# An adaLN layer on eight cores: banks for the last unit's output projections, x updated in two parts, and a new order of calls

## The chip, the cores and the metric

The kernel runs on the 8 cores of one Trainium2 chip. Each core computes one of the 8 sequences by itself, and no core waits for another. The metric is the device time in microseconds of the slowest core. A core has five engines that take their instructions in order and meet through semaphores: TensorE (PE), VectorE (DVE), ScalarE (ACT), GpSimd (POOL) and SyncE (SP), which issues DMA transfers.

## What is computed

One layer on x of 8 x 256 x 256 (sequence, token, feature), with six modulation vectors from `silu(c) @ wmod`:

```python
h = _layernorm(x) * (1 + ca) + sa
x = x + ga * attention(h)
h = _layernorm(x) * (1 + cb) + sb
x = x + gb * ffn(h)
```

Attention is a gated delta rule: 16 key heads of 128, each with 2 value heads of 128. Keys, queries and values are projected from h, go through a causal convolution of 4 taps, keys are normalised, and then per value head a state is updated from token to token:

```python
qkv = causal_conv(h @ W_qkv.T); z = h @ W_z.T
Sk = k_t @ state
state = state * d_t + outer(k_t, (v_t - Sk) * b_t)
o = q_t @ state
y = (rmsnorm(o) * norm_w * silu(z)) @ W_out.T
```

The second half is a mixture of 16 experts (4 of them for each token) with a shared expert.

## The kernel before

The kernel has two phases, `attention_phase` and `experts_phase`, with a barrier of all engines between them. The change lies in the first, which takes about 306 of 379 us; the second is left as it is.

**Tiling.** The 16 heads are taken in 8 units of 2 heads (`n` is the unit). The 256 tokens are two chunks of 128 (`c`, or `g` in the inverse). Within a chunk the recurrence is solved at once: a triangular system per value head (4 per unit and chunk) is inverted in fp16 by doubling (blocks of 2, 4, 8, 16, 32, 64: `level` forms a product on TensorE, VectorE masks it into N; `update` multiplies again, ScalarE takes the bank into XZ), and used in `solve(n, i, c)`, refined twice by `residual(n, i, c)`, which multiplies in fp32. Then come the state at the chunk's end (`state`), its reads for the second chunk (`read_state`, KS and QS, VectorE's `right_sides`), `outputs`, the RMS scale (`output_squares` on ScalarE, then `normalise_outputs` on GpSimd: a power and a multiplication into On), `turn_outputs` (transposes of On), `gate_outputs` (VectorE, into gated) and `project_outputs(n, c, b)`, which adds into the sum `yacc` in PSUM bank 0 over all units.

**Kinds of TensorE's calls.** `project(n, step, b)` multiplies in fp32r, with weights split in a high part (ScalarE, `split_high`) and a low part (GpSimd, `split_low`): six matmuls a head. `level`, `update`, `solve`, `start_inverse`, `spread_decay` and the fillers (`keep_busy(times, bank)`, 512 columns of zeros) are fp16 or bf16. All others (`turn`, `turn_outputs`, `gram`, `residual`, `outputs`, `state`, `read_state`, `project_outputs`, `modulate`, `spread_gates`) are full fp32.

**Order.** Each engine's calls are written out by hand, one line for each: a first part for units 0 to 2, a loop in which up to five units overlap, and a last part. In TensorE's loop at L753, one turn has calls of units i - 4 to i. What one engine has to another goes through seven rotating PSUM banks (`BANK_ORDER`): each use has a number, `fills` and `empties` count up, `wait_free` waits until the use before it in the bank is emptied. `LAST_USES` (L68) gives the order of the last uses of bank P1 by hand.

**SyncE** loads weights of a unit when its buffer is emptied. For its last step it waits until KS, Ot0 and Ot1 of unit 5 are emptied, loads the rest of the modulation weights (`wmod_rest`, 1 MB, L336), and then four tiles of expert weights when the projections of unit 7 are emptied. `modulate` and `spread_gates` read `wmod_rest`; the gates of x come from `spread_gates` through VectorE's `take_gates` (five operations, L1700 to L1707).

**The end of the phase.** VectorE waits until all output projections are done and then does six operations:

```python
for c in range(CHUNKS):
    xadd = yacc[c] * gates          # L1998
    x[c] = x[c] + xadd              # L2000
    bn_stats(stats2[c], x[c])       # L2002
```

## Time and profile before

| | us |
|---|---|
| median of 3 runs (lowest, highest) | 381.45 (381.07, 381.47) |
| the profiled execution | 381.1 |
| its span, slowest core | 379.3 |
| spans of the 8 cores | 377.8 to 379.3 |
| attention phase, from the span's start | 0 to 306.4 |
| of it: start-up to the second half of unit 1's q projection | 0 to 47.6 |
| of it: one turn of TensorE's loop (units 3 to 5) | 32.2 |
| of it: from the last unit's first solve | 274.5 to 306.4 |
| experts phase | 306.4 to 379.3 |

The profile is of one execution on the slowest core, core 2. Times in it count from the span's start. Rows of the timeline give the start, the busy time, the engine, the line, the operation, the output and inputs by name, shapes and the count of instructions that were merged; in brackets stands idle time before it and what ended it. Matmuls overlap in these rows, so what one costs is read from its start to the next one's start.

### The profile page before, as it was taken

The page shows a single profiled execution, that of the slowest core. Times are in us where ns is not written, and L with a number is a line of the kernel's source. Part 1 is how long each engine was busy: PE and PEld are TensorE (multiplying, and loading weights), DVE is VectorE, ACT ScalarE, POOL GpSimd, SP SyncE. Part 2 cuts the span into 40 slices and gives each one's busy share as a digit, 9 for nine tenths or more (in the row PEclk, how much of TensorE's full clock was granted, in tenths as well). Part 3 has the DMA queues.
Part 4 walks back from the last instruction along what each step waited for, and adds up shares of the span by engine and source line. Part 5 has one row for each costly group of instructions (what it writes and reads, how often), then busy time and mean ns, then how long its engine had stood idle before and what let it go on. Part 6 is the DMA issues. An engine that isn't in the chain of part 4 may idle for free. (4 is left out here: it accounts for less than half of the span.)

```text
span 379.3 us, 9271 instructions; the slowest of 8 cores (377.8 to 379.3 us)
## 1 busy us (share of the span) xinstructions
PE 357.5 (94%) x3424; PEld 314.8 (83%) x3424; DVE 290.1 (76%) x619; ACT 262.5 (69%) x702; POOL 210.7 (56%) x188
## 2 busy tenths in 40 slices
PE   6977899999999999999999999999999889999995
PEld 4555768889899989999999999998778747999894
DVE  3589978989888997897898889787333667667765
ACT  3663776897888779868877887885835144576563
POOL 0248835549636917935862895390120355799753
PEclk9799999999999999999999999999999999999999
DMA  7970320500310340070052018104610059700000
GB/s 192 307 243 3 88 84 0 167 4 4 113 58 2 83 142 3 2 225 2 0 153 75 2 53 230 33 2 136 200 39 18 0 132 286 250 1 2 0 3 28
DMA packets 9548, 31.90 MB, mean 84 GB/s; under 512 B 2016, under 2 KB 2752, under 8 KB 8352
## 3 DMA queue, kind: packets, MB, share of 16 engines
q1 hardware_dynamic: 9216, 30.79, 27.3%
q8 instruction: 28, 0.46, 0.5%
q10 hardware_dynamic: 288, 0.52, 0.4%
q14 instruction: 16, 0.13, 0.1%
HBM read 31.05 MB, written 0.26 MB: 83 GB/s over the span
## 5 line engine op out<-in xcount | busy, mean ns | idle before, releaser
L1374 POOL TENSOR_TENSOR Wl<-W,Wh 128x512 fp32r<-128x512 f32 x48 | 61.6, 1288 | 63.9 <-ACT Wh L971 50.1
L401 PE MATMUL ps<-hh,Wh 128*128 128x256 f32 x192 | 56.9, 318 | 3.2 <-DVE PT L1559 0.9
L1026 ACT ACTIVATE XZ<-ps 128x512 f16<-128x512 f32 x80 | 45.1, 601 | 12.4 <-PE ps L478 12.1
L402 PE MATMUL ps<-hh,Wl 128*128 128x256 f32 x192 | 50.0, 282 | 0.0
L1382 POOL TENSOR_TENSOR U<-Araw,ident 128x512 f16<-128x512 f32 (+1 forms) x32 | 41.3, 1299 | 14.6 <-DVE Araw L1551 13.8
L1509 DVE SCALAR_TENSOR_TENSOR rawv<-ps,W,rawv 128x255 f32<-128x255 f32 (+2 forms) x96 | 41.7, 475 | 4.7 <-ACT rawv L977 4.0
L1578 DVE TENSOR_TENSOR N<-ps,mlev 128x256 f16<-128x256 f32 x96 | 37.8, 417 | 6.9 <-PE ps L465 6.5
L401 PEld LDWEIGHTS ps<-hh,Wh 128*128 128x128 f32 x192 | 36.6, 190 | 6.8 <-issue 5.0
L406 PE MATMUL ps<-hl,Wh 128*128 128x256 f32 x192 | 38.4, 281 | 0.0
L402 PEld LDWEIGHTS ps<-hh,Wl 128*128 128x128 f32 x192 | 36.8, 192 | 0.1
L1396 POOL TENSOR_TENSOR oscale<-omean,half 128x4 f32<-128x4 f32 x16 | 17.1, 1069 | 35.4 <-ACT omean L1066 35.4
L971 ACT ACTIVATE Wh<-W 128x512 fp32r<-128x512 f32 x45 | 28.7, 637 | 9.9 <-PE ps L406 9.9
L451 PE MATMUL ps<-Y,U 128*128 128x128 f32 x256 | 35.2, 280 | 0.3 <-issue 0.2
L1034 ACT ACTIVATE Y<-ps 128x512 f32<-128x512 f32 x48 | 28.7, 598 | 8.5 <-PE ps L496 6.3
L542 PE MATMUL ps<-WO,gated 128*128 128x256 f32 x128 | 33.6, 389 | 0.8 <-DVE gated L1621 0.8
L451 PEld LDWEIGHTS ps<-Y,U 128*128 128x128 f32 x256 | 31.5, 191 | 1.5 <-issue 1.1
L406 PEld LDWEIGHTS ps<-hl,Wh 128*128 128x128 f32 x192 | 29.7, 190 | 0.0
L2131 PE MATMUL ps_ffn<-hh,Fh 128*128 128x256 f32 x96 | 26.0, 292 | 0.6 <-ACT hh L2244 0.6
L478 PE MATMUL ps<-XZ,N 128*128 128x64 f16 x384 | 26.2, 193 | 0.0
L542 PEld LDWEIGHTS ps<-WO,gated 128*128 128x128 f32 x128 | 22.3, 190 | 3.5 <-DVE gated L1621 1.5
L2132 PE MATMUL ps_ffn<-hh,Fl 128*128 128x256 f32 x96 | 25.0, 282 | 0.0
L1530 DVE TENSOR_TENSOR_SCAN E<-ps,diagb 128x512 f32<-128x512 f32 x16 | 19.5, 1221 | 6.6 <-PE ps L432 6.5
(218 smaller groups left out, 1016.3 us busy)
## 6 DMA issues: line engine op xcount, KB each, us to landing
W<-in_wh SPq DMA_DIRECT2D x7, 1552.0 KB, 8.2
F_rest<-in_fw SPq DMA_DIRECT2D x16, 384.0 KB, 11.7
WO<-in_wo SPq DMA_DIRECT2D x8, 512.0 KB, 3.8
W<-in_fw SPq DMA_DIRECT2D x8, 384.0 KB, 6.6
N<-in_ident SPq DMA_DIRECT2D x6, 256.0 KB, 10.1
W<-in_wh SPq DMA_DIRECT2D x1, 1280.0 KB, 9.3
late<-in_wmod_rest SPq DMA_DIRECT2D x1, 1024.0 KB, 8.4
esel<-in_esel SPq DMA_DIRECT2D x1, 528.0 KB, 9.3
```

The lines of the kernel that those rows point to most:

```text
L401: pe.matmul(out, Wh[s][:, b, h, :], k.hh[:, h, :], start=(h == 0), stop=False)
L402: pe.matmul(out, Wl[s][:, b, h, :], k.hh[:, h, :], start=False, stop=False)
L406: last = pe.matmul(out, Wh[s][:, b, h, :], k.hl[:, h, :], start=False, stop=(h == KH - 1))
L451: last = pe.matmul(bank(step)[:, q * P:(q + 1) * P], left(q), right(q), start=True, stop=True)
L542: last = pe.matmul(yacc[:, c, :], gated[:, c, q * P:(q + 1) * P], of(WO, n)[:, b, v, :], start=False, stop=True, skip_group_check=True)
L971: act.activation(Wh[s][:], projection_weights(n, step), ACT.Copy).then_inc(high_done[s], 1)
L1026: ins = act.activation(both, bank(step).rearrange("p (w j b) -> p w j b", w=2, b=b), ACT.Copy)
L1034: empties(act.activation(Y[:, 4 * c:4 * c + 4, :].rearrange("p q n -> p (q n)"), bank(step), ACT.Copy), step)
L1374: pool.tensor_tensor(Wl[s][:], projection_weights(n, step), Wh[s][:].bitcast(fp32), ALU.subtract) \
L1382: pool.tensor_tensor(out[:, 4 * c:4 * c + 4, :], Araw[:, c].rearrange("p b v t -> p (b v) t"), k.ident[:].unsqueeze(1).broadcast_to([P, 4, ...
L1509: last = dve.scalar_tensor_tensor(out[:, b, back:T], src[:, b, 0:T - back], tap(n, step, back, b), out[:, b, back:T], ALU.mult, ALU.add)
L1578: empties(dve.tensor_tensor(half(N[b][:], b, g, 0), columns(bank(step)[:, 0:256], b), mask, ALU.mult), step)
```

## The change

- `LAST_USES` for bank P1 takes unit 6's uses too: S of unit 6 now stands ahead of Ot1 of unit 5.
- The output projections of unit 7 go to `y_last`, the two banks of Xt0 and Xt1, and start their sum there; `yacc` is complete with unit 6.
- `normalise_outputs` of unit 7 keeps only its power on GpSimd; the multiplication is VectorE's `scale_last_outputs`.
- x is updated in two parts: `add_earlier(c)` with `yacc`, two operations for each chunk; `add_last(c)` with `y_last[c]`, two operations and the statistics. `xadd` lies in E instead of On.
- `take_gates` stands ahead of `right_sides(7)`; `spread_gates` and `modulate` are placed anew.
- The calls of all four engines stand in a new order, within the first part, the loop and the last part. TensorE's fillers change in number: 5 for 3 and 13 for 9 in start-up, 7 more behind the turned keys, none in the last unit's inverse, 7 for 12 at the end.

The diff, cut to TensorE's loop, its end, and the edits that are no reordering; the other engines' lists and TensorE's first part are reordered in the same manner. Of VectorE the end of its list stands. Line numbers behind @@ are those of the files.

```diff
@@ -67,7 +67,8 @@
 }
 LAST_USES = {
     "P1": [
-        ("S", 7), ("Ot1", 6), ("QS", 7), ("PY0", 7), ("PY1", 7), ("Ot0", 7), ("Ot1", 7),
+        ("S", 6), ("Ot1", 5), ("QS", 6), ("PY0", 6), ("PY1", 6), ("Ot0", 6), ("S", 7), ("Ot1", 6), ("QS", 7),
+        ("PY0", 7), ("PY1", 7), ("Ot0", 7), ("Ot1", 7),
     ],
 }
 USES = {b: len(steps) * UNITS for b, steps in BANK_ORDER.items()}
@@ -172,7 +173,7 @@
         omean = sb("omean", [P, 8])
         oscale = sb("oscale", [P, 8])
         On = sb("On", [P, 8, P])
-        xadd = On[:, 0:4, :].rearrange("p (c h) n -> p c (h n)", c=CHUNKS)
+        xadd = E[:, 0].rearrange("p c b t -> p c (b t)")
         gated = sb("gated", [P, CHUNKS, PER_UNIT * VPH * P])
 
 
@@ -202,6 +203,7 @@
         ps_mod = [bank("Xt0")[:, 0:2], bank("S")[:, 0:2]]
         x_turned = [bank("Xt1")[:, 0:T], bank("Y0_0")[:, 0:T]]
         assert BANK_ORDER["A0"][0] == "k" and BANK_ORDER["A1"][0] == "dec0"
+        y_last = [bank(f"Xt{c}")[:, 0:HID] for c in range(CHUNKS)]
         mod2 = bank("k")[:, 0:4]
         gate_rows = bank("dec0").rearrange("p (w n) -> p w n", w=2)
 
@@ -537,10 +539,13 @@
                 if n == 0:
                     pe.wait_ge(y_zeroed, 1)
                 pe.wait_ge(of(wo_loaded, n), 16 * (n // 2 + 1))
+                if n == UNITS - 1 and b == 0:
+                    wait_free(pe, f"Xt{c}", UNITS)
                 for v in range(VPH):
                     q = 2 * b + v
-                    last = pe.matmul(yacc[:, c, :], gated[:, c, q * P:(q + 1) * P], of(WO, n)[:, b, v, :],
-                                     start=False, stop=True, skip_group_check=True)
+                    last = pe.matmul(yacc[:, c, :] if n < UNITS - 1 else y_last[c], gated[:, c, q * P:(q + 1) * P],
+                                     of(WO, n)[:, b, v, :], start=(n == UNITS - 1 and q == 0),
+                                     stop=True, skip_group_check=True)
                 if b == PER_UNIT - 1:
                     last.then_inc(projected[c], 1)
 
@@ -579,17 +584,17 @@
             modulate_first(0)
             modulate_first(1)
             turn_x()
-            keep_busy(3, "k", 0)
+            keep_busy(5, "k", 0)
             project_decays()
             project(0, "k", 0)
             project(0, "k", 1)
-            keep_busy(9, "q", 0)
+            keep_busy(13, "q", 0)
             project(0, "q", 0)
             project(0, "q", 1)
-            keep_busy(4, "res1_0", 0)
-            turn(0, "Kt")
             turn_decays()
             keep_busy(6, "res1_0", 0)
...
             for i in range(4, 8):
                 project(i - 1, "q", 1)
+                read_state(i - 3, "KS")
+                level(i - 2, 16, 0)
                 update(i - 2, 8, 1)
-                read_state(i - 3, "KS")
+                read_state(i - 3, "QS")
                 project_outputs(i - 4, 0, 1)
-                level(i - 2, 16, 0)
                 level(i - 2, 16, 1)
-                read_state(i - 3, "QS")
+                update(i - 2, 16, 0)
+                solve(i - 3, 0, 1)
                 turn(i - 1, "Kt")
-                solve(i - 3, 0, 1)
+                project_outputs(i - 4, 1, 0)
+                residual(i - 3, 1, 1)
                 update(i - 2, 16, 1)
-                project_outputs(i - 4, 1, 0)
-                update(i - 2, 16, 0)
-                residual(i - 3, 1, 1)
+                level(i - 2, 32, 0)
                 project(i - 1, "z0", 0)
+                project(i - 1, "z0", 1)
+                turn(i - 1, "Kback")
+                update(i - 2, 32, 0)
+                solve(i - 3, 1, 1)
                 level(i - 2, 32, 1)
-                project(i - 1, "z0", 1)
-                level(i - 2, 32, 0)
+                spread_decay(i - 1, 1)
                 outputs(i - 3, 0)
-                turn(i - 1, "Kback")
-                spread_decay(i - 1, 1)
-                solve(i - 3, 1, 1)
-                update(i - 2, 32, 0)
-                update(i - 2, 32, 1)
                 gram(i - 1, 0)
                 residual(i - 3, 2, 1)
+                level(i - 2, 64, 0)
+                update(i - 2, 32, 1)
+                gram(i - 1, 1)
                 level(i - 2, 64, 1)
-                gram(i - 1, 1)
+                solve(i - 3, 2, 1)
                 project(i - 1, "v0", 0)
                 project(i - 1, "v0", 1)
-                level(i - 2, 64, 0)
-                solve(i - 3, 2, 1)
+                project(i - 1, "z1", 0)
                 update(i - 2, 64, 1)
-                project(i - 1, "z1", 0)
                 update(i - 2, 64, 0)
                 project(i - 1, "z1", 1)
+                outputs(i - 3, 1)
                 solve(i - 2, 0, 0)
-                outputs(i - 3, 1)
                 start_inverse(i - 1, 0)
                 start_inverse(i - 1, 1)
                 project(i - 1, "v1", 0)
+                project(i - 1, "v1", 1)
                 residual(i - 2, 1, 0)
+                level(i - 1, 2, 0)
                 level(i - 1, 2, 1)
-                level(i - 1, 2, 0)
-                project(i - 1, "v1", 1)
                 turn(i - 1, "V0t")
                 project_outputs(i - 4, 1, 1)
+                solve(i - 2, 1, 0)
                 update(i - 1, 2, 1)
-                solve(i - 2, 1, 0)
+                update(i - 1, 2, 0)
                 project(i, "k", 0)
-                update(i - 1, 2, 0)
                 residual(i - 2, 2, 0)
                 turn_outputs(i - 3, 0)
+                turn(i - 1, "V1t")
+                level(i - 1, 4, 1)
                 level(i - 1, 4, 0)
-                level(i - 1, 4, 1)
-                turn(i - 1, "V1t")
                 solve(i - 2, 2, 0)
                 project(i, "k", 1)
                 turn_outputs(i - 3, 1)
+                update(i - 1, 4, 0)
                 spread_decay(i, 0)
-                update(i - 1, 4, 0)
                 update(i - 1, 4, 1)
                 project_outputs(i - 3, 0, 0)
                 level(i - 1, 8, 0)
                 state(i - 2)
                 level(i - 1, 8, 1)
+                update(i - 1, 8, 0)
                 project(i, "q", 0)
-                update(i - 1, 8, 0)
-
+
+            project(7, "q", 1)
...
             solve(6, 2, 0)
+            update(7, 4, 0)
+            update(7, 4, 1)
+            state(6)
+            project_outputs(4, 1, 1)
+            level(7, 8, 1)
+            level(7, 8, 0)
             turn_outputs(5, 1)
-            project_outputs(4, 1, 1)
-            update(7, 4, 1)
-            update(7, 4, 0)
...
             residual(6, 2, 1)
+            spread_gates(0, 0)
+            level(7, 64, 0)
             level(7, 64, 1)
...
-            update(7, 64, 0)
             project_outputs(5, 0, 0)
             solve(7, 0, 0)
             outputs(6, 1)
             residual(7, 1, 0)
             project_outputs(5, 0, 1)
             solve(7, 1, 0)
+            spread_gates(0, 1)
+            residual(7, 2, 0)
             turn_outputs(6, 0)
-            keep_busy(1, "res2_0", 7)
-            residual(7, 2, 0)
+            spread_gates(1, 0)
+            solve(7, 2, 0)
+            spread_gates(1, 1)
+            modulate(0, 0)
+            modulate(0, 1)
+            state(7)
             project_outputs(5, 1, 0)
-            solve(7, 2, 0)
+            read_state(7, "KS")
             project_outputs(5, 1, 1)
-            state(7)
+            turn_outputs(6, 1)
             modulate(1, 0)
-            keep_busy(2, "KS", 7)
-            read_state(7, "KS")
-            spread_gates(0, 0)
-            turn_outputs(6, 1)
             modulate(1, 1)
-            spread_gates(0, 1)
-            modulate(2, 0)
-            modulate(2, 1)
             solve(7, 0, 1)
             read_state(7, "QS")
             residual(7, 1, 1)
-            project_outputs(6, 1, 0)
+            project_outputs(6, 0, 0)
             solve(7, 1, 1)
             outputs(7, 0)
             residual(7, 2, 1)
-            spread_gates(1, 0)
-            spread_gates(1, 1)
+            project_outputs(6, 0, 1)
             solve(7, 2, 1)
-            project_outputs(6, 0, 0)
+            modulate(2, 0)
+            modulate(2, 1)
             outputs(7, 1)
-            project_outputs(6, 0, 1)
+            project_outputs(6, 1, 0)
             turn_outputs(7, 0)
             modulate(3, 0)
             project_outputs(6, 1, 1)
+            modulate(3, 1)
             project_outputs(7, 0, 0)
+            turn_outputs(7, 1)
             project_outputs(7, 0, 1)
-            modulate(3, 1)
-            turn_outputs(7, 1)
             keep_busy(3)
             project_outputs(7, 1, 0)
             project_outputs(7, 1, 1)
-            keep_busy(12)
+            keep_busy(7)
...
@@ -1395,6 +1397,8 @@
                 pool.wait_ge(o_meaned[c], n + 1)
                 pool.tensor_tensor(oscale[:, 4 * c:4 * c + 4], omean[:, 4 * c:4 * c + 4], k.half[:, 0:4], ALU.pow) \
                     .then_inc(o_scaled[c], 1)
+                if n == UNITS - 1:
+                    return
                 if n:
                     wait_filled(pool, f"Ot{c}", n - 1)
                 pool.wait_ge(o_scaled[c], n + 1)
...
@@ -1612,6 +1616,30 @@
                 empties(dve.tensor_tensor(O[:, 4:8, :].rearrange("p q n -> p (q n)"), bank("PY1"),
                                           DQS[:].rearrange("p q n -> p (q n)"), ALU.add), "PY1")
 
+            def scale_last_outputs(c):
+                wait_filled(dve, f"Ot{c}", UNITS - 2)
+                dve.wait_ge(o_scaled[c], UNITS)
+                dve.tensor_tensor(On[:, 4 * c:4 * c + 4, :], O[:, 4 * c:4 * c + 4, :],
+                                  oscale[:, 4 * c:4 * c + 4].unsqueeze(2).broadcast_to([P, 4, P]),
+                                  ALU.mult).then_inc(o_normed[c], 1)
+
+            def add_earlier(c):
+                dve.wait_ge(gate_step, 5)
+                for other in range(CHUNKS):
+                    dve.wait_ge(projected[other], UNITS - 1)
+                dve.tensor_tensor(xadd[:, c, :], yacc[:, c, :], k.gates[:, 0, :], ALU.mult).then_inc(x_step, 1)
+                dve.wait_ge(x_step, 2 * c + 1)
+                dve.tensor_tensor(k.x[:, c, :], k.x[:, c, :], xadd[:, c, :], ALU.add).then_inc(x_step, 1)
+
+            def add_last(c):
+                dve.wait_ge(projected[c], UNITS)
+                dve.wait_ge(x_step, 2 * CHUNKS)
+                dve.tensor_tensor(xadd[:, c, :], y_last[c], k.gates[:, 0, :], ALU.mult).then_inc(x_step, 1)
+                dve.wait_ge(x_step, 2 * CHUNKS + 2 * c + 1)
+                dve.tensor_tensor(k.x[:, c, :], k.x[:, c, :], xadd[:, c, :], ALU.add).then_inc(x_step, 1)
+                dve.wait_ge(x_step, 2 * CHUNKS + 2 * c + 2)
+                dve.bn_stats(k.stats2[:, c, :], k.x[:, c, :]).then_inc(k.stats2_done, 1)
+
             def gate_outputs(n, c):
                 if n == 0:
                     dve.wait_ge(nw_in, 16)
...
             level(7, 64, 1)
-            level(7, 64, 0)
+            take_residual(7, 1, 0)
             second_outputs(6)
-            take_residual(7, 1, 0)
+            take_residual(7, 2, 0)
             gate_outputs(6, 0)
-            take_residual(7, 2, 0)
             decay_solution(7)
+            take_gates()
             right_sides(7)
             gate_outputs(6, 1)
             take_residual(7, 1, 1)
             take_residual(7, 2, 1)
             second_outputs(7)
+            scale_last_outputs(0)
             gate_outputs(7, 0)
-            take_gates()
+            scale_last_outputs(1)
+            take_modulation()
             gate_outputs(7, 1)
-            take_modulation()
-
-            dve.wait_ge(gate_step, 5)
-            for c in range(CHUNKS):
-                dve.wait_ge(projected[c], UNITS)
-            for c in range(CHUNKS):
-                dve.tensor_tensor(xadd[:, c, :], yacc[:, c, :], k.gates[:, 0, :], ALU.mult).then_inc(x_step, 1)
-                dve.wait_ge(x_step, 2 * c + 1)
-                dve.tensor_tensor(k.x[:, c, :], k.x[:, c, :], xadd[:, c, :], ALU.add).then_inc(x_step, 1)
-                dve.wait_ge(x_step, 2 * c + 2)
-                dve.bn_stats(k.stats2[:, c, :], k.x[:, c, :]).then_inc(k.stats2_done, 1)
+            add_earlier(0)
+            add_earlier(1)
+            add_last(0)
+            add_last(1)
```

## Rows read from the trace of the kernel before

**Rows 1.** The page's first part: busy us, share of the span and instructions of each engine.
```profile
PE 357.5 (94%) x3424; PEld 314.8 (83%) x3424; DVE 290.1 (76%) x619; ACT 262.5 (69%) x702; POOL 210.7 (56%) x188
```

**Rows 2.** The table by stretch: window, its length, PE, PEld, DVE, ACT, POOL busy, clock, DMA.
```profile
104.49:136.72 32.23, 32.23 (x359) 30.29 (x355) 28.81 (x63) 26.07 (x74) 18.56 (x16) 1.00 0.25 78
```

**Rows 3.** The timeline of TensorE at a projection: start us, busy us, engine, line, operation, count.
```profile
63.49 0.30 PE L465 MATMUL ps<-XZ,U 128*128 128x64 f16 x4
63.62 0.36 PE L401 MATMUL ps<-hh,Wh 128*128 128x256 f32 x1
63.82 0.28 PE L402 MATMUL ps<-hh,Wl 128*128 128x256 f32 x1
63.94 0.28 PE L401 MATMUL ps<-hh,Wh 128*128 128x256 f32 x1
```

**Rows 4.** The timeline of TensorE: a residual; an update and output projections from either side.
```profile
64.54 1.13 PE L451 MATMUL ps<-Y,U 128*128 128x128 f32 x8
65.51 0.60 PE L420 MATMUL ps<-ident,rawv 128*128 128x128 f32 x4
...
256.77 0.28 PE L475 MATMUL ps<-N,XZ 128*128 128x64 f16 x4
...
257.01 1.11 PE L542 MATMUL ps<-WO,gated 128*128 128x256 f32 x4
257.95 0.40 PE L465 MATMUL ps<-XZ,U 128*128 128x64 f16 x8
...
258.42 0.61 PE L531 MATMUL ps<-ident,On 128*128 128x128 f32 x4
258.86 1.03 PE L542 MATMUL ps<-WO,gated 128*128 128x256 f32 x4
259.73 0.28 PE L475 MATMUL ps<-N,XZ 128*128 128x64 f16 x4
```

**Rows 5.** The timeline of TensorE: the state product of unit 6, with its wait.
```profile
260.89 1.10 PE L509 MATMUL ps<-EY,Ktok 128*128 128x256 f32 x4 [0.29 <-DVE gated L1621]
```

**Rows 6.** SyncE's load of the late weights (timeline), its us to landing (page), its first reader.
```profile
260.86 0.35 SPq L336 DMA_DIRECT2D late<-in_wmod_rest  x1
...
late<-in_wmod_rest SPq DMA_DIRECT2D x1, 1024.0 KB, 8.4
...
271.95 0.58 PE L561 MATMUL ps<-scT,late 128*128 128x1 f32 x4
```

**Rows 7.** The timelines of VectorE, GpSimd and TensorE: right sides and outputs of the last unit.
```profile
284.75 1.13 DVE L1602 SCALAR_TENSOR_TENSOR R<-ps,tokw,V 128x128 f32<-128x128 f32 x4 [3.04 <-PE ps L517]
...
297.13 0.68 DVE L1700 COPY gates<-ps 128x512 f32<-128x512 f32 x1
...
300.86 0.74 DVE L1621 SCALAR_TENSOR_TENSOR gated<-ps,nw,silz 128x512 f32<-128x512 f32 x1
...
303.79 0.42 DVE L1998 TENSOR_TENSOR On<-ps,gates 128x256 f32<-128x256 f32 x1 [2.05 <-PE ps L542]
...
305.95 0.43 DVE L2002 BATCH_NORM_STATS2 ln_stats<-x 128x6 f32<-128x256 f32 x1
...
298.43 1.04 POOL L1401 TENSOR_TENSOR On<-O,oscale 128x512 f32<-128x512 f32 x1
...
299.53 0.66 PE L531 MATMUL ps<-ident,On 128*128 128x128 f32 x4
...
301.66 1.99 PE L542 MATMUL ps<-WO,gated 128*128 128x256 f32 x8 [0.83 <-DVE gated L1621]
```

**Rows 8.** The timeline of TensorE in start-up: fillers and the decays' projection.
```profile
10.37 1.49 PE L361 MATMUL ps<-zeros 128*128 128x512 f16 x3
11.78 1.97 PE L388 MATMUL ps<-hT,wab 128*64 128x256 f32 x4
```

**Rows 9.** The timeline: the transposes of unit 7's keys (Kt) and back (Kback).
```profile
237.63 0.61 PE L420 MATMUL ps<-ident,rawk 128*128 128x128 f32 x4
...
241.63 0.63 PE L420 MATMUL ps<-ident,Ktok 128*128 128x128 f32 x4
```

468 lines of the change are left out of this document (232 added, 236 removed).

## The prediction, made before the result was known

> **What bounds the kernel now.** I read the page's busy shares first: TensorE is busy 94% of the span and every other engine has slack [rows 1]. Next the table by stretch: one turn of the long loop takes 32.23 us, TensorE's busy time is the whole of it, and VectorE has 3.4 us of slack, ScalarE 6.2, at the full clock [rows 2]; the two turns behind it read 32.22 and 32.23. So from unit 3 to the middle of unit 7 the time is the sum of TensorE's own steps, from start to start. Before that (start-up) and behind it (the last unit's inverse, its outputs and the update of x) it is a chain through the other engines, and there I go through the timeline.
>
> **What a change of kind costs.** TensorE runs three kinds of calls: half precision (levels, updates, solves, spread decays, fillers), the split projections (fp32r) and full fp32. I read starts, not busy times, because matmuls overlap. The first matmul of a projection behind a level holds the engine 0.20 us (63.62 to 63.82), the next one 0.12 (to 63.94) [rows 3]. An output projection entered from an update takes 0.94 us (257.01 to 257.95), the same call entered from another fp32 call 0.87 (258.86 to 259.73) [rows 4]. So the price lies on the entry from half precision: 0.07 to 0.08 us for a projection or an fp32 product; for a transpose no pair of rows shows it, and I bound it by 0.
>
> **Counting the entries.** I wrote the calls out in order from the code of both versions. Entries from half precision fall from 169 to 128 in the whole phase; in one turn of the loop from 21 to 14 (into projections 9 to 7, into fp32 products 11 to 5, into transposes 1 to 2). From the second half of unit 2's q projection (73.5 us) to the start of the last unit's solve (274.5 us) they fall from 129 to 91, 38 fewer, and there TensorE is the bound but for the last 14 us. Take 0.05 each: some are entries into transposes, and before the change two per turn went straight from fp32 to a projection, which are pairs that had been cheap already. 38 x 0.05 = **-1.9 us** (ends: 38 x 0 = 0 and 38 x 0.08 = -3.0). That is 0.35 us a turn: 32.23 would become 31.9.
> A rule of the Trainium skill speaks against this term. "TensorE: Matmul & The Clock Gate", section "Back-to-back issue gap", gives the spacing of matmuls by the columns alone, 256 of them about 109 ns at the full clock, whatever came before. Inside a run of one kind the trace agrees (0.12 us); at the entry from half precision it doesn't (0.20) [rows 3]. By that rule this term would be 0.
>
> **The last unit's inverse.** Before, state of unit 6 must wait until VectorE has gated the second half of unit 5's outputs, because that half stands ahead of it in bank P1: 0.29 us shown as idle [rows 5]. The new list for P1 puts S and then Ot1 of unit 5, so this wait goes; so do the three fillers in this stretch (512 columns each, 3 x 2 x 0.12 = 0.7 us of work, by the 0.12 for 256 columns [rows 3]), which mostly filled waits. What is late next is the inverse itself, level by level through VectorE and ScalarE. I take **-0.4 us** (ends 0 and -1.2).
> The price of it: the gating of Ot1 of unit 5 comes some 3 us later within this stretch, and SyncE holds the load of the late modulation weights behind it. It was issued at 260.86 and took 8.4 us, so it was there at 269.3, and its first reader came at 271.95 [rows 6]. It now lands near 272 on the old time scale, and the first spread of the gates stands ahead of the last level. Behind the waiting TensorE would be both last levels and with them the solve. The four tiles of expert weights now also leave later and not on top of this load. I take **+0.1 us** (ends 0 and +0.9).
>
> **The last outputs.** Three edits.
> (1) The gates chain on VectorE, 3.73 us from 297.13 to 300.86 [rows 7], moves from behind the last gating but one to a place ahead of right_sides(7). VectorE was idle there for 3.04 us before 284.75 [rows 7], so it sticks out by 3.73 - 3.04 = 0.7 us, and behind it wait the right sides, and then the whole second half of the last unit, where every step waits for the one before: **+0.7 us** (ends 0.5 and 0.9).
> (2) Scaling the last outputs moves from GpSimd (1.04 us) to VectorE (0.68 for an operation of 512 columns) [rows 7]: **-0.4 us** (ends 0 and -0.5; it adds no wait, as VectorE is idle then).
> (3) The update of x. Before, from the start of the last transposes at 299.53: the gating waits for the gates and starts at 300.86, the projections start at 301.66, and six operations on x follow from 303.79 to 305.95 + 0.43 = 306.38 [rows 7]. That is 6.85 us. After: transposes to their end 0.66, gating to 1.4, the four operations on the earlier sum 4 x 0.45 = 1.8 to 3.2 (0.45 from one to the next, as 303.79 to 305.95 is five of them less the shorter step behind the statistics), add_last(0) 1.25 to 4.45, add_last(1) 1.35 to 5.8. TensorE meanwhile does transposes 0.44, project_outputs(7, 0, 1) 0.94, three fillers 0.7, two projections 1.87, done at 4.0 with the semaphore at 4.2: before 4.45, so it is no longer late, and the bound there is VectorE. 5.8 - 6.85 = **-1.05 us** (ends -0.7 and -1.4). The banks of their own cost TensorE nothing: the waits on Xt0 and Xt1 are for banks that were emptied in the inverse, and x keeps its sum.
> Together -0.75 us. The fillers at the end fall from 12 to 7; they end ahead of VectorE's last step in both, so 0.
>
> **Start-up.** Three fillers run from 10.37 to 11.78, ahead of the decays' projection and the first k projection [rows 8], 0.47 us each, twice what they take later; now five. Two more are 0.9 us on this core, where the engine came to the projection almost without a wait; on a core whose x came early they fill a wait. I take **+0.5 us** (ends 0 and 0.9). The 13 fillers for 9 behind the k projection end before the low part of q is there (9 end near 17.7, the projection starts at 18.5), so 0. The order of ScalarE and GpSimd in unit 0 changes the low part of z1 and the key scale by about 0.3 us each way, beside chains that end later: 0.
>
> **Sum.** -1.9 - 0.4 + 0.1 - 0.75 + 0.5 = -2.45 us. The profiled execution took 381.1 us for a span of 379.3, so 381.1 - 2.45 = 378.65. It lies 0.35 below the median of the runs (381.45), and I set the forecast against the median: **379.0 us**. Its own range is 377.3 to 380.6.
>
> **Rivals.**
> *Kinds are free to change* (the change doesn't do what it says): the entry only shows a pipeline that fills while it would have filled anyway, so the first term is 0. For it: the extra is a start to start distance of one instruction. Against it: whole output projections are longer by 0.07. Time: 379.0 + 1.9 = 380.9, the same within what a measurement of this kernel can tell, 0.2% or 0.76 us. Chance 0.13.
> *A tight chain in the loop takes the place of the kinds* (slower): the new order puts fewer steps between the transposes of the keys, Kt, and those back, Kback. The chain between them, ScalarE's squares, a floor on VectorE, the power on GpSimd, the scaling on VectorE, took from 237.63 to 241.63, 4.0 us [rows 9]. TensorE's work from Kt to Kback is now the transposes 0.44, an output projection 0.94, a residual 0.97 (64.54 to 65.51), an update 0.24 (256.77 to 257.01) [rows 4], a level 0.13 and a whole projection 12 x 0.12 + 0.08 = 1.5 [rows 3], 4.2 us; a solve, an update, a level and an outputs product that stood between have gone elsewhere. Two tenths of slack are left, and key_scale stands on GpSimd among low parts and other operations that take 1.0 us or more (1.04 for 512 columns [rows 7]). From 0.35 us a turn on the wait eats what the entries give, from 0.6 on, over the loop's four turns, the whole gain. With one such operation ahead of the key scale each time a turn waits 1.04 - 0.2 = 0.84, four turns 3.4, and the time is 379.0 + 3.4 = 382.4. For it: three in-order queues lie on that chain, each with other work that was moved. Against it: VectorE's slack of 3.4 us a turn [rows 2]. Chance 0.13.
> *Start-up and tail give it back*: the fillers cost 0.9, the gates' load 0.9, the gates chain 0.9, and the wait that went was worth nothing. That is 0.4 + 0.8 + 0.2 + 0.4 = 1.8 above the forecast less the 0.6 that units 0 to 2 may give by a better order (their waits sum to over 3 us): 380.2, still faster by 0.3%. Chance 0.12.
>
> **How the numbers follow.** Forecast 0.62; it lies faster by over 0.2% (under 380.7) in all its range. Faster: 0.62 + 0.11 of the third rival, 0.73; same (380.7 to 382.2): the first rival and the edges, 0.15; slower: 0.12. The range takes the forecast's own and the first and third rivals, and one side of the loop's wait: 376.8 (all ends of the entries, the inverse and x on the good side) to 381.8.
>
> **What would show it.** In the profile after: a turn of the loop at 31.9 us with TensorE busy throughout (right), or over 32.2 with idle time ahead of the Kback transposes (second rival); first matmuls of projections as long as before but fewer of them; no idle time ahead of the state product of unit 6; whether the first spread of gates waits for the load; VectorE's right sides right behind the gates chain, about 0.7 us late; from the last transposes to the last statistics 5.8 us; the first k projection later by up to 0.9 us. The forecast is wrong if turns are not shorter, since that term is most of it.

## The result, and the profile after

The changed kernel takes 376.88 us (median of 4 runs, 376.4 to 377.2) against 381.35 (381.07 to 381.47) for the kernel before on the same chip: ratio 0.988, 95% interval [0.987, 0.989], 4.5 us faster. The forecast was 379.0 (2.4 us faster) with a range of 376.8 to 381.8: the direction held, the size was little more than half of what came, and the time lies at the very edge of the range. The profiled execution took 376.4 us for a span of 374.6. Of all executions below one, of the variant with three fillers, took 418.1 us, with half of the chip's cores at a granted clock of 0.81 to 0.84; it is left out of that variant's numbers.

Busy time, share of the span and instructions of each engine, on the page of the changed kernel (slowest core, core 4):

```profile
PE 355.9 (95%) x3426; PEld 313.3 (84%) x3426; DVE 294.8 (79%) x625; ACT 260.6 (70%) x702; POOL 209.2 (56%) x186
```

TensorE is still the one that is full, as in [rows 1]. The table by stretch has the turns of the loop, from one start of `project(i - 1, "q", 1)` to the next, and as its last row the stretch ahead of the loop:

```profile
core 4: us, PE busy (x) PEld busy (x) DVE busy (x) ACT busy (x) POOL busy (x), PEclk, DMA share, GB/s
105.36:136.91 31.55, 31.55 (x358) 29.84 (x355) 28.77 (x63) 26.28 (x75) 21.10 (x18) 1.00 0.24 81
136.91:168.62 31.71, 31.67 (x355) 29.85 (x353) 27.75 (x61) 25.84 (x74) 19.69 (x17) 1.00 0.20 63
168.62:200.07 31.45, 31.45 (x354) 29.74 (x353) 27.73 (x61) 25.83 (x74) 19.67 (x17) 1.00 0.21 68
200.07:232.06 31.99, 31.70 (x355) 29.81 (x354) 28.31 (x60) 26.01 (x74) 18.61 (x16) 1.00 0.23 68
73.63:105.36 31.73, 30.68 (x354) 28.09 (x352) 28.95 (x60) 26.29 (x76) 18.87 (x16) 1.00 0.16 55
```

A turn of 32.23 us [rows 2] became 31.45 to 31.71 in the first three; the fourth is 31.99, with a wait of 0.46 behind `solve(i - 2, 0, 0)`, and was 33.08, but then with one more `read_state` in it.

The turn of 31.45 is the one without a wait, and it can be laid call by call beside the turn of 32.23 (a call's time is from its start to the next one's). Ten calls that were entered from half precision and no longer are become 0.06 to 0.09 shorter each: `project` of q, z0, z1 and v1 (one half each), `read_state` KS, `project_outputs(i - 4, 1, 0)`, both `outputs`, `gram(i - 1, 0)` and `residual(i - 2, 2, 0)`, together 0.76. The pair `gram(i - 1, 1)` and `project(i - 1, "v0", 0)` is 0.09 longer, and the other calls together are 0.10 shorter. That is the whole of the 0.78.

The stretch ahead of the loop is the one that lost: 31.73 us with TensorE busy for 30.68, where before it took 30.96 (73.53 to 104.49). By stretches, cut where both kernels start the same call (before on core 2, after on core 4; the forecast's term for entries is spread over the stretches by their count):

| from, to | before | after | difference | forecast |
|---|---|---|---|---|
| span's start, `project(2, "q", 1)` | 73.53 | 73.63 | +0.10 | +0.5 |
| to `project(3, "q", 1)` | 30.96 | 31.73 | +0.77 | -0.15 |
| to `solve(7, 0, 0)`: loop and inverse of unit 7 | 170.03 | 165.96 | -4.07 | -2.05 |
| to the last transposes | 25.01 | 24.80 | -0.21 | +0.3 |
| to the first matmul of the experts | 7.18 | 6.06 | -1.12 | -1.05 |

The sum is -4.53, and the experts phase is 0.2 shorter. The third row is where most of the miss lies. From the second row on, the eight cores of each of the two profiles agree within 0.2 us in each row. Only the start-up differs from core to core, by 1.3 us before and 1.9 after; core 2 before had a granted clock of 0.50 to 0.88 from 8 to 16 us and core 4 after 1.00, and core 4 against core 4, both at 1.00, makes the first row +0.38.

TensorE's timeline of the changed kernel, beside [rows 4] and [rows 5]: entries, the state of unit 6 and the tail:

```profile
196.92 1.11 PE L546 MATMUL ps<-WO,gated 128*128 128x256 f32 x4
197.86 0.28 PE L467 MATMUL ps<-XZ,U 128*128 128x64 f16 x4
...
257.55 1.13 PE L511 MATMUL ps<-EY,Ktok 128*128 128x256 f32 x4
258.51 1.03 PE L546 MATMUL ps<-WO,gated 128*128 128x256 f32 x4
259.38 0.40 PE L467 MATMUL ps<-XZ,U 128*128 128x64 f16 x8
...
268.58 0.70 PE L577 MATMUL ps<-late,scT 128*128 128x256 f32 x2
...
296.12 0.66 PE L533 MATMUL ps<-ident,On 128*128 128x128 f32 x4
...
298.12 1.89 PE L546 MATMUL ps<-WO,gated 128*128 128x256 f32 x8
...
302.18 0.59 PE L2192 MATMUL ps_ffn<-N,ident 128*128 128x512 f16 x2 [0.65 <-PEq L120]
```

An output projection entered from half precision takes 0.94 (196.92 to 197.86) and from fp32 0.87 (258.51 to 259.38), as before: the price has not changed, only how often it is paid. `state(6)` at 257.55 has no wait. VectorE in the tail, beside [rows 7]:

```profile
279.84 0.42 DVE L1731 TENSOR_SCALAR diagb<-gates 128x512 f32<-128x512 f32 x1
280.30 0.43 DVE L1733 TENSOR_SCALAR diagb<-diagb 128x512 f32<-128x512 f32 x1
280.76 0.69 DVE L1735 SCALAR_TENSOR_TENSOR gates<-diagb 128x512 f32<-128x512 f32 x1
281.64 1.13 DVE L1606 SCALAR_TENSOR_TENSOR R<-ps,tokw,V 128x128 f32<-128x128 f32 x4 [0.19 <-PE ps L519]
...
296.81 0.75 DVE L1649 SCALAR_TENSOR_TENSOR gated<-ps,nw,silz 128x512 f32<-128x512 f32 x1 [0.61 <-PE ps L533]
...
301.42 0.43 DVE L1641 BATCH_NORM_STATS2 ln_stats<-x 128x6 f32<-128x256 f32 x1
```

The right sides (L1606) wait for TensorE and not for the gates, whose chain took 2.9 us (278.52 to 281.4) instead of 3.73: the first `tensor_scalar` takes 0.42. In the kernel before it took 1.29, beside GpSimd's scaling of On from 298.43 to 299.47 [rows 7]:

```profile
298.46 1.29 DVE L1703 TENSOR_SCALAR diagb<-gates 128x512 f32<-128x512 f32 x1
```

### The profile page after: what moved, and what is told of

Read it like the earlier page. It is cut to its first block and busy times, and to the rows that moved or that the text cites. A ratio compares the mean times of both kernels' runs of the same rounds, so it can differ in the third digit from the quotient of the medians.

```text
span 374.6 us, 9282 instructions; the slowest of 8 cores (372.7 to 374.6 us)
## 1 busy us (share of the span) xinstructions
PE 355.9 (95%) x3426; PEld 313.3 (84%) x3426; DVE 294.8 (79%) x625; ACT 260.6 (70%) x702; POOL 209.2 (56%) x186
## 5 line engine op out<-in xcount | busy, mean ns | idle before, releaser
L1028 ACT ACTIVATE XZ<-ps 128x512 f16<-128x512 f32 x80 | 46.3, 605 | 15.6 <-PE ps L480 15.4
L403 PE MATMUL ps<-hh,Wh 128*128 128x256 f32 x192 | 54.7, 307 | 1.8 <-DVE PT L1563 0.6
L453 PE MATMUL ps<-Y,U 128*128 128x128 f32 x256 | 34.2, 276 | 0.2 <-issue 0.2
L467 PEld LDWEIGHTS ps<-XZ,U 128*128 128x128 f16 x384 | 19.7, 97 | 7.5 <-issue 4.0
```

What stands on the lines that cost most here:

```text
L403: pe.matmul(out, Wh[s][:, b, h, :], k.hh[:, h, :], start=(h == 0), stop=False)
L453: last = pe.matmul(bank(step)[:, q * P:(q + 1) * P], left(q), right(q), start=True, stop=True)
L1028: ins = act.activation(both, bank(step).rearrange("p (w j b) -> p w j b", w=2, b=b), ACT.Copy)
```

## Experiments

Times are medians against the kernel before on the same chip (381.1 to 381.5). The changed kernel's ratio is 0.9878.

**The tail's edits alone, in the old order.** `y_last`, `add_earlier`, `add_last` and `scale_last_outputs` as in the change, `take_gates()` ahead of `right_sides(7)`, and in TensorE's list (`modulate` moves behind `state(7)`):

```diff
             level(7, 64, 1)
-            modulate(0, 0)
-            modulate(0, 1)
+            spread_gates(0, 0)
+            spread_gates(0, 1)
...
             solve(7, 1, 0)
+            spread_gates(1, 0)
+            spread_gates(1, 1)
             turn_outputs(6, 0)
```

> The kernel before with the edits of the last unit alone: banks Xt0 and Xt1 for its output projections, x updated in two parts, its outputs scaled on VectorE, the gates taken ahead of right_sides(7) (spread_gates moved ahead of modulate for it). The order of all other calls is that of before. Theory A (the tail gives 1.4 to 1.5 us, the rest of the gain of 4.5 us is the order's): 381.4 - 1.1 (x) - 0.4 (scaling) + 0 to 0.2 (gates) = 379.9 to 380.1. Theory B (my sum: the gates chain costs 0.7): 380.65. Theory C (the tail gives what the prediction missed, another 2 us): 378. And of the gates chain: if its tensor_scalar of 512 columns (1.29 us before) was slow because GpSimd scaled On beside it, it now takes 0.42; if it is slow by itself, 1.29 again.

Measured: 381.47 us, ratio 1.0005 [0.9996, 1.0013]: nothing. Theory C is out, and A and B gave too much. The trace shows both sides. From the last transposes to the experts it is 6.37 us instead of 7.18. Against it stand +0.60 from `solve(7, 0, 0)` to `state(7)` (7.85 for 7.25), where two of the four `spread_gates` stood on the path; +0.26 from `state(6)` to `solve(7, 0, 0)` (13.88 for 13.62), where the other two took the place of the much shorter `modulate`; and +0.25 from `solve(7, 0, 1)` to the last transposes. Together these are +0.3, and so are the medians (381.47 against 381.21). The `tensor_scalar` took 0.42. So the tail's edits pay only with the new places of these calls (7.33 us from `solve(7, 0, 0)` to `state(7)` in the changed kernel); within the new order the next run prices the largest of them.

**x in one part again** (in the changed kernel):

```diff
-            add_earlier(0)
-            add_earlier(1)
-            add_last(0)
-            add_last(1)
+            dve.wait_ge(gate_step, 5)
+            for c in range(CHUNKS):
+                dve.wait_ge(projected[c], UNITS)
...
```

> The changed kernel with x in one part again: the last unit's output projections go into the sum with the others, and VectorE's six operations stand behind them. The scaling on VectorE and the place of the gates stay. By the prediction's term: 376.9 + 1.05 = 377.95, and from the start of the last transposes to the first matmul of the experts 6.06 + 1.1 = 7.15 us. If the two parts were worth nothing and the scaling or the earlier gates gave it: 376.9.

Measured: 377.51 us, ratio 0.9897 [0.9882, 0.9912]. From the last transposes to the experts 6.95 us, 0.89 more, and so on all eight cores. The medians differ by 0.63 only. VectorE's timeline has the old wait back:

```profile
297.03 0.75 DVE L1647 SCALAR_TENSOR_TENSOR gated<-ps,nw,silz 128x512 f32<-128x512 f32 x1 [0.61 <-PE ps L533]
300.36 0.42 DVE L2026 TENSOR_TENSOR E<-ps,gates 128x256 f32<-128x256 f32 x1 [2.59 <-PE ps L544]
```

Without the old gates chain the one-part form is cheaper than it was (6.95 for 7.18), so the two parts are worth 0.9 by the profile, 0.6 by the medians, and not all of 1.05.

**Five more entries a turn**, by swaps of neighbours in TensorE's loop:

```diff
                 level(i - 2, 16, 0)
+                read_state(i - 3, "QS")
                 update(i - 2, 8, 1)
-                read_state(i - 3, "QS")
...
+                turn(i - 1, "Kt")
                 solve(i - 3, 0, 1)
-                turn(i - 1, "Kt")
...
+                update(i - 2, 64, 1)
                 project(i - 1, "z1", 0)
-                update(i - 2, 64, 1)
...
+                turn(i - 1, "V0t")
                 level(i - 1, 2, 1)
-                turn(i - 1, "V0t")
...
+                level(i - 1, 4, 1)
                 turn(i - 1, "V1t")
-                level(i - 1, 4, 1)
```

> The changed kernel with five swaps of neighbours in TensorE's loop, each of which puts one call of half precision between two calls of another kind: 5 more entries from half precision a turn, 20 in all, with the same calls and matmuls. Two are entries into a projection or an output projection, three into transposes or what follows them. By my term of 0.05 us an entry: a turn 31.45 + 0.25 = 31.70, total 376.9 + 1.0 = 377.9. By the price the turns suggest, 0.08 to 0.10 an entry: a turn 31.85 to 31.95, total 378.5 to 378.9. If entries into transposes are free: 2 x 0.09 a turn, 31.63, total 377.6. If kinds are free and the gain came from waits that went: 31.45 and 376.9.

Measured: 380.73 us, ratio 0.9993 [0.9984, 1.0002]: 3.85 us for 20 entries, more than any theory. The expectation had the sorts wrong: counted in the code, four of the five new entries a turn go into a projection or an fp32 product and one into transposes. A turn took 32.5 instead of 31.45. Call by call, start to start, a new entry of the first sort costs 0.05 to 0.08 (`project_outputs(i - 4, 0, 1)` 0.95 for 0.86, `project(z1, 0)` 0.80 for 0.72, `project_outputs(i - 4, 1, 1)` 0.94 for 0.87, `project_outputs(i - 4, 1, 0)` 0.92 for 0.87), the one into transposes 0.03. That is 0.3 to 0.4 of the 1.04 a turn; the rest are waits (`update(i - 2, 16, 1)` 0.59 for 0.26, `turn(i - 1, "Kt")` 0.59 for 0.44, `project(v0, 1)` 0.86 for 0.72).

**Three entries a turn into fp32 products**, where that run had no wait or I expected none:

```diff
                 level(i - 2, 16, 0)
+                read_state(i - 3, "QS")
                 update(i - 2, 8, 1)
-                read_state(i - 3, "QS")
...
+                level(i - 2, 64, 0)
                 residual(i - 3, 2, 1)
-                level(i - 2, 64, 0)
...
+                turn(i - 1, "V0t")
                 level(i - 1, 2, 1)
-                turn(i - 1, "V0t")
```

> The changed kernel with three swaps of neighbours a turn, each of which puts one level of half precision between two full-fp32 products that stood together, at places where the last experiment showed no wait: 3 more entries from half precision into fp32 products a turn, 12 in the loop; calls and matmuls are the same. The turns of the changed kernel are 31.55, 31.71, 31.45 and 32.00 us. By my term of 0.05 an entry: +0.15 a turn, total +0.6. By 0.08 (an output projection 0.945 from half precision, 0.864 from fp32): +0.24 a turn, total +1.0. By the 0.2 that the run with five swaps seems to say (3.85 us for 20): +0.6 a turn, +2.4; I hold that 0.6 of that run's 1.0 a turn were waits. If kinds are free: 0.

Measured: 380.33 us, ratio 0.998 [0.9971, 0.9988]; a turn 32.41, 0.96 more. Again three times 0.08, and 0.6 of one wait, whose cause is in the rows; a further 0.09 lies ahead of `residual(i - 3, 2, 1)`. TensorE of this run:

```profile
172.67 1.11 PE L546 MATMUL ps<-WO,gated 128*128 128x256 f32 x4
173.62 0.28 PE L467 MATMUL ps<-XZ,U 128*128 128x64 f16 x4
173.74 0.28 PE L477 MATMUL ps<-N,XZ 128*128 128x64 f16 x4
173.85 0.28 PE L480 MATMUL ps<-XZ,N 128*128 128x64 f16 x4
174.56 0.40 PE L498 MATMUL ps<-RB,XZ 128*128 128x128 bf16 x4 [0.43 <-ACT RB L1045]
```

and ScalarE:

```profile
172.87 0.60 ACT L1028 ACTIVATE XZ<-ps 128x512 f16<-128x512 f32 x1 [1.32 <-PE ps L480]
173.37 0.62 ACT L973 ACTIVATE Wh<-W 128x512 fp32r<-128x512 f32 x1
173.89 0.62 ACT L1045 ACTIVATE RB<-R 128x512 bf16<-128x512 f32 x1
```

ScalarE takes the bank of `update(i - 2, 8, 1)` before it rounds RB. With the update 0.95 us later, ScalarE stands idle for 1.32, RB comes late, and the solve waits for it.

**Three entries again, calls with more room:**

```diff
                 start_inverse(i - 1, 0)
-                start_inverse(i - 1, 1)
                 project(i - 1, "v1", 0)
+                start_inverse(i - 1, 1)
...
+                turn(i - 1, "V0t")
                 level(i - 1, 2, 1)
-                turn(i - 1, "V0t")
...
-                update(i - 1, 2, 0)
                 project(i, "k", 0)
+                update(i - 1, 2, 0)
```

> The changed kernel again with three swaps a turn that each put one call of half precision between two of another kind, this time calls with more room: start_inverse(i-1, 1) behind project(v1, 0) (a new entry into a projection), level(i-1, 2, 1) behind the transposes of V0 (a new entry into an output projection, the one into the transposes stays), update(i-1, 2, 0) behind project(k, 0) (a new entry into a residual). If an entry costs 0.08 and the 0.6 of waits a turn of the last such run came from ScalarE's queue (it rounds RB behind the XZ of update(i-2, 8, 1), which had moved 0.95 us): +0.24 a turn, total +1.0, no idle time. By my term of 0.05: +0.15 a turn, +0.6. If TensorE loses time at each entry that no record shows (0.2 to 0.3): +0.6 a turn or more, +2.4 to 3.6.

Measured: 379.04 us, ratio 0.9937 [0.9923, 0.995]; a turn 31.95 to 31.99. Its timeline has one entry of each sort:

```profile
188.71 0.40 PE L453 MATMUL ps<-ident,XZ 128*128 128x128 f16 x4
188.92 0.36 PE L403 MATMUL ps<-hh,Wh 128*128 128x256 f32 x1
189.12 0.28 PE L404 MATMUL ps<-hh,Wl 128*128 128x256 f32 x1
...
191.20 0.28 PE L467 MATMUL ps<-XZ,U 128*128 128x64 f16 x4
191.31 1.11 PE L546 MATMUL ps<-WO,gated 128*128 128x256 f32 x4
192.26 0.39 PE L498 MATMUL ps<-RB,XZ 128*128 128x128 bf16 x4
192.48 0.28 PE L477 MATMUL ps<-N,XZ 128*128 128x64 f16 x4
192.60 0.28 PE L480 MATMUL ps<-XZ,N 128*128 128x64 f16 x4
192.99 0.35 PE L403 MATMUL ps<-hh,Wh 128*128 128x256 f32 x1
```

The projection's first matmul takes 0.20 (188.92 to 189.12), the output projection 0.95; with `residual(i - 2, 2, 0)`, 0.97 for 0.89, the three add 0.23. The rest of the 0.5 a turn is one gap of 0.27 ahead of `project(i, "k", 0)` (192.60 to 192.99), of which no row names the cause (on ScalarE `take_start(i - 4, 1)` stands ahead of the call that empties this projection's bank, and that start now comes 0.8 late; this is inferred). So the rows give the price of 0.08 once more, and a call had again not been moved in this loop without a wait; no run has entries added and nothing else.

**fp32 ahead of a projection:**

```diff
+                outputs(i - 3, 1)
                 project(i - 1, "z1", 1)
-                outputs(i - 3, 1)
...
+                turn_outputs(i - 3, 0)
                 project(i, "k", 0)
                 residual(i - 2, 2, 0)
-                turn_outputs(i - 3, 0)
...
+                turn_outputs(i - 3, 1)
                 project(i, "k", 1)
-                turn_outputs(i - 3, 1)
```

> The changed kernel with three full-fp32 calls a turn (outputs(i-3, 1), turn_outputs(i-3, 0), turn_outputs(i-3, 1)) moved from behind a projection to just ahead of it. Entries from half precision stay as many; what is new is three pairs a turn that go straight from fp32 to a projection, 12 in the loop. By the prediction's argument such pairs are cheap: a turn stays at 31.45, total 376.9. If a projection pays for its first matmul whenever the call ahead is of another kind, fp32 too: a turn 31.45 + 3 x 0.08 = 31.69, total 377.8 to 377.9. A wait ahead of one of the moved calls would show as idle time and is to be taken off.

Measured: 381.0 us, ratio 0.9994 [0.9985, 1.0003]; a turn 1.1 longer. Nearly all of that is in waits: 0.36 ahead of `project(v1, 0)`, whose bank ScalarE has not emptied of z1, and some 0.7 ahead of `turn_outputs(i - 3, 1)`, which comes too early. TensorE's waits in the loop:

```profile
PE ps L533 <- DVE gated L1649: 1.4, 4, 0.4
PE ps L403 <- ACT silz L1010: 0.3, 2, 0.2
```

The first new pair takes what the two calls took: `outputs` 0.89 and 0.89, `project(z1, 1)` 0.79 and 0.79. At the other two single calls change and the sums hardly do: `turn_outputs(i - 3, 0)`, `project(k, 0)`, `residual(i - 2, 2, 0)` and `turn(i - 1, "V1t")` together 2.63 for 2.56 (the residual is 0.09 longer, the transposes ahead of the projection 0.05 shorter), `turn_outputs(i - 3, 1)` and `project(k, 1)` 1.18 for 1.24. In sum the three groups take 5.49 for 5.47. The total time can't tell it, the starts can: over the three, an excursion from half precision through fp32 into a projection pays once.

**Unit 2's order mended:**

```diff
             project(2, "v0", 1)
             solve(0, 2, 1)
+            project(2, "z1", 0)
             update(1, 64, 1)
             update(1, 64, 0)
-            project(2, "z1", 0)
             project(2, "z1", 1)
-            start_inverse(2, 1)
             start_inverse(2, 0)
+            start_inverse(2, 1)
...
-            rounded(2, 1)
             rounded(2, 0)
+            rounded(2, 1)
...
             take_residual(0, 2, 1)
+            query_products(2, 1)
             level(1, 64, 1)
             level(1, 64, 0)
-            query_products(2, 1)
-            first_level(2, 1)
             first_level(2, 0)
+            first_level(2, 1)
```

> The changed kernel with the order in unit 2 mended, where it lost 0.77 us between 73.6 and 105.4 us: GpSimd rounds chunk 0 first (VectorE finishes Araw of chunk 0 1.2 us before that of chunk 1, and GpSimd stood 1.95 us idle for chunk 1), VectorE and TensorE take first_level and start_inverse in the same order, and query_products(2, 1) goes ahead of two levels. If the loss is this order's: the stretch from project(2, q, 1) to project(3, q, 1) takes 31.2 to 31.4 instead of 31.73, total 376.9 - 0.3 to 0.5. If VectorE is the bound there whatever the order: 31.7, no change. If it is the first operations on XZ that are slow because GpSimd runs beside them (1.3 us each for 512 columns of fp16): their rows stay at 1.3, and the gain is under 0.3.

Measured: 375.83 us, ratio 0.9859 [0.9844, 0.9874], and the stretch takes 30.85 us for 31.73, more than expected. GpSimd in this run:

```profile
86.93 2.53 POOL L1384 TENSOR_TENSOR U<-Araw,ident 128x512 f16<-128x512 f32 x2 [0.76 <-DVE Araw L1555]
```

and TensorE, where `start_inverse` runs without a break:

```profile
91.25 0.61 PE L453 MATMUL ps<-ident,XZ 128*128 128x128 f16 x8
91.69 1.12 PE L453 MATMUL ps<-Y,PT 128*128 128x128 f32 x8
```

In the changed kernel, on GpSimd and on TensorE:

```profile
87.72 2.53 POOL L1384 TENSOR_TENSOR U<-Araw,ident 128x512 f16<-128x512 f32 x2 [1.95 <-DVE Araw L1555]
...
91.09 0.40 PE L453 MATMUL ps<-ident,XZ 128*128 128x128 f16 x4
92.02 0.40 PE L453 MATMUL ps<-ident,XZ 128*128 128x128 f16 x4 [0.53 <-DVE XZ L1572]
```

In the changed kernel GpSimd asked first for the chunk that VectorE finishes last, and stood idle for 1.95 us; now it is idle for 0.76 and starts 1.2 us earlier, counted from `project(2, "q", 1)`. The run reorders the lists of TensorE, VectorE and GpSimd together, so which of the three gave how much of the 0.88 is not shown.

**Three fillers at the start instead of five:** `keep_busy(3, "k", 0)`.

> The changed kernel with three fillers instead of five ahead of the decays' projection, as before. My term: -0.5 us (376.4) because each filler takes 0.47 there at half clock. Rival: without them the clock comes back later and the first k and q projections take the time back (k 1.90 and q 4.82 us before, 1.45 and 4.64 after): 376.9, with the same arrival at project(0, z0, 0).

Measured: 376.07 us (three executions), ratio 0.9873 [0.9858, 0.9888]: not told apart from 0.9878. On core 1 TensorE reached the decays' projection early and waited 0.95 us for h; the granted clock was 0.50 from 10 to 14 us (1.2 GHz) and 0.61 to 16 us, where k's matmuls take 0.21 each instead of 0.12. The starts say more than the total. `project(0, "z0", 0)` started at 24.0 to 25.4 us on the eight cores, in the changed kernel at 23.9 to 25.8. The slowest core reached it at 25.36 here, at 25.66 to 26.66 in the ten profiles with five fillers (the changed kernel and its other variants), and at 25.05 to 25.41 in the three with the old start-up. So the slower clock takes something back on core 1, but on the slowest core two more fillers cost some 0.5 us, as the prediction had it.

**P1's order alone, in the kernel before:**

```diff
             solve(6, 2, 0)
-            turn_outputs(5, 1)
...
             level(7, 8, 1)
+            turn_outputs(5, 1)
             read_state(6, "KS")
```

with `LAST_USES` as in the change and `gate_outputs(5, 1)` behind `level(7, 8, 1)` on VectorE.

> The kernel before with bank P1's order alone changed: state of unit 6 ahead of the second transposed outputs of unit 5 (on TensorE, VectorE and in the bank's list). By the prediction the wait of 0.29 us ahead of state(6) goes: 381.3 - 0.3 to 0.4. Rival: the inverse of unit 7 is bound by its own levels from there on, and the time comes back at the next wait, so that state(6) starts earlier and solve(7, 0, 0) as late as before: 381.3.

Measured: 381.0 us, ratio 1.0002 [0.9993, 1.0011]. `state(6)` came 26.20 us behind `project(7, "q", 1)` instead of 26.66, and `solve(7, 0, 0)` 14.01 behind it instead of 13.62. The rival holds: alone, the wait that went comes back in the inverse, 0.39 of its 0.46 us.

**GpSimd beside the gates:**

```diff
             normalise_outputs(6, 1)
+            pool.wait_ge(gate_step, 1)
+            pool.tensor_tensor(Wl[0][:], Wh[0][:].bitcast(fp32), Wh[0][:].bitcast(fp32), ALU.subtract).then_inc(gate_beside, 1)
...
```

> The changed kernel with two subtractions of 512 columns on GpSimd (their result is not used) let go by the first of the five operations that take the gates, so that they run beside the others. If the tensor_scalar from SBUF to SBUF took 1.29 us before and 0.42 after because GpSimd ran beside it or did not: it takes 1.2 to 1.3 again, the chain from the copy to the last multiplication 3.7 us instead of 2.9, and the time grows by up to 0.7. If it was something else (the place, the source): 0.42 and 2.9 us.

Measured: 378.18 us (a single execution), 1.3 above the changed kernel. VectorE and GpSimd, rows of core 4:

```profile
279.65 0.69 DVE L1735 SCALAR_TENSOR_TENSOR diagb<-gates 128x512 f32<-128x512 f32 x1
280.26 1.26 DVE L1736 TENSOR_SCALAR diagb<-gates 128x512 f32<-128x512 f32 x1
281.56 1.15 DVE L1738 TENSOR_SCALAR diagb<-diagb 128x512 f32<-128x512 f32 x1
282.74 0.69 DVE L1740 SCALAR_TENSOR_TENSOR gates<-diagb 128x512 f32<-128x512 f32 x1
...
279.70 1.54 POOL L1501 TENSOR_TENSOR Wl<-Wh 128x512 fp32r<-128x512 f32 x1 [0.22 <-DVE gates L1733]
281.32 1.10 POOL L1503 TENSOR_TENSOR Wl<-Wh 128x512 fp32r<-128x512 f32 x1
```

Both `tensor_scalar` take 1.26 and 1.15 instead of 0.42 and 0.43, and each ends 0.3 us behind one of GpSimd's operations (281.24 and 282.42): VectorE waited for GpSimd. From `state(7)` to `solve(7, 0, 1)` it is 6.11 us instead of 4.84, on each of the eight cores, which is the 1.3. A chain of 3.7 us there is on the path, as the forecast had it; what it missed is that the chain is 2.9 when GpSimd is idle.

**TensorE's loop in the old order, all else as changed.** The 67 lines of the loop are those of the kernel before.

> The changed kernel with TensorE's loop alone in the order of the kernel before (21 entries from half precision a turn for 14); the other engines' loops, the parts ahead of it and behind it stay as changed. The order of TensorE alone at 0.08 an entry of a product or projection, 0.03 of a transpose and 0.01 less for each exit from a projection: (8 x 0.08 - 0.03 + 7 x 0.01) = 0.7 a turn, four turns +2.8, and waits where the queues of the others no longer fit, on top: 379.7 or more. By 0.05 an entry: 0.35 a turn, 378.3. If the gain of the loop came from the other engines' order: 376.9.

Measured: 401.73 us, ratio 1.0535 [1.0521, 1.0549]. TensorE's waits in the loop:

```profile
PE ps L477 <- DVE N L1582: 7.2, 7, 1.2
PE ps L498 <- ACT XZ L1022: 4.7, 4, 1.3
PE ps L467 <- ACT XZ L1028: 4.5, 4, 1.1
```

A turn takes 38.06 us. The entries are 0.7 of the 6.6 at most; the rest are waits like these, since VectorE's and ScalarE's lists still take the halves of the inverse in the other order. TensorE's new order can't be had without theirs, and this run can't measure the entries.

**Unit 2 mended and the first spread of the gates behind `solve(6, 2, 1)`:**

```diff
-            spread_gates(0, 0)
             level(7, 64, 0)
             level(7, 64, 1)
             solve(6, 2, 1)
+            spread_gates(0, 0)
```

> The kernel with unit 2 mended (375.8 us in its run, its stretch 30.85 us instead of 31.73) and the first spread of the gates moved from ahead of the last two levels of unit 7 to behind solve(6, 2, 1). On some cores the changed kernel waits up to 0.8 us there for the late weights (from state(6) to solve(7, 0, 0) 13.7 us on most, 13.8 to 14.6 on some), and where it doesn't, TensorE waits 0.5 us at the following updates. Theory: 13.5 to 13.7 on every core, total 375.3 to 375.8. Rival: the solve waits for its own chain through VectorE and the spread now delays it: 13.9 and more, no gain.

Measured: 375.84 us, ratio 0.9857 [0.9843, 0.987], the same as without it. From `state(6)` to `solve(7, 0, 0)` it is 13.87 or 13.88 us on each of the eight cores: no core waits for the load any more, and all pay 0.15 (13.72 on a core of the changed kernel that doesn't wait). The rival holds.

## Why the forecast was right or wrong

- **What a change of kind costs: the step that failed.** The mechanism was right and its term of the sum, 38 entries at 0.05 = -1.9 us, was too small. The rows gave 0.07 to 0.08 for an entry into a projection or an fp32 product [rows 3, 4], and I took 0.05 as a mean over all. The runs show 0.08 at nearly each such entry and 0 to 0.03 at a transpose, and those that went were all of the dear sort: per turn 2 into projections and 6 into products, against one more into transposes, 2 x 0.076 + 6 x 0.08 - 0.03 = 0.6. With 0.01 less for each of some 7 calls of half precision no longer placed behind a projection (`update` 0.24 behind one, 0.23 elsewhere) that is 0.67 of the 0.78 a turn. Counted by sorts over the whole stretch, 44 dear entries went and 6 into transposes came: 44 x 0.08 - 6 x 0.03 + 0.34 for the calls no longer behind a projection = 3.7 us, more even than 38 x 0.08 = 3.0, the end that I gave.
- **The page on the spacing of matmuls.** The trace has both of its cases again: 0.12 us inside a run of one kind, 0.20 at the entry (188.92 to 189.12 in the run with calls with more room). The prediction read it too narrowly: the section "Back-to-back issue gap" of the Trainium skill's page "TensorE: Matmul & The Clock Gate" gives the formula that the 109 ns are worked out from, an estimate, for a matmul by itself, and says that in a stream weight loads and matmuls together set the spacing.
- **Pairs from fp32 to a projection are cheap:** right, but no reason to lower the price, since such a pair is not counted among the entries.
- **The inverse of unit 7.** -0.4 and +0.1 forecast. Loop and inverse together gave 4.07. Of the entries 41 dear ones went there and 6 into transposes came, with the calls no longer behind a projection 3.4 us; new waits of 0.8 in the loop (the turns that are not 31.45) stand against it. So some 1.5 is left for the inverse. The wait ahead of `state(6)` is gone, but alone it is worth nothing. The three fillers that left held 1.45 us, waits among them, which fits; no run took them away alone, so this part of the cause is not shown.
- **The late load:** right in kind. Issued at 261.22, it took 7.2 us, and core 4 reads it at 268.58 without a wait; on core 4 of the run with x in one part TensorE waited 0.63 us for it, and `solve(7, 0, 0)` came 0.84 later than on a core that doesn't wait.
- **The gates chain, +0.7:** wrong, near 0 (`state(7)` to `solve(7, 0, 1)` 4.84 us for 4.83). Its length came from a row that GpSimd had stretched.
- **Scaling on VectorE, -0.4:** right in the changed kernel (from GpSimd's last power to the last transposes 1.86 us for 2.25, `solve(7, 2, 1)` to the last transposes 6.46 for 6.84); in the old order the second of these was 7.09, so it too needed the new places, and no run has it alone. **x in two parts, -1.05:** -1.12 in the profile (from the last transposes to the last statistics 5.73 us, forecast 5.8), 0.6 to 0.9 by its own run.
- **Start-up, +0.5:** right where it was priced: `project(0, "z0", 0)` came at 25.83 for 25.33 on these two cores.
- **Units 0 to 2, taken as 0:** wrong both ways. From there to `project(2, "q", 1)` units 0 and 1 gave 0.4 back, which left +0.1 in the table's first row, and unit 2 lost 0.77. I named orders there as beside the chains without following what GpSimd does in unit 2.
- **Rivals:** kinds are not free, and start-up and tail did not give the gain back. The chain from Kt to Kback didn't wait (4.1 us from 172.93 to 177.03, of TensorE's own work), but the runs with swaps show waits of 0.3 to 0.7 a turn at three other chains for moves of one call: its idea was sound, its place was not.

## What to carry to other kernels

When rows give a price for a sort of step, multiply by that price and count the sorts apart; a round lower figure for caution threw away 1.1 us here, and one count over all sorts another 0.7. Where TensorE is the bound, as in this loop, grouping calls of one kind paid 0.08 us for each entry saved into a projection or an fp32 product, but only with the lists of the other engines reordered too: one call moved by 0.24 to 0.95 us cost more in waits than three entries. And ask of each duration taken from a trace what ran beside it.
